# Graph layers: gathers written out one by one, 32 row slots in the first edge pass, and softmax denominators computed with 128-column weights

## The chip, the cores and the metric

The kernel runs on one core of one Trainium2 chip. The metric is the device time of one launch in microseconds. TensorE is the matrix engine, VectorE, ScalarE and GpSimd are the others that compute, and SyncE starts most of the transfers. In the rows they are PE (with PEld for its weight loads), DVE, ACT, POOL and SP.

## What is computed

A graph of N = 3125 nodes (256 features) and E = 53125 edges, sorted by destination, passes through one attention layer (8 heads of 32) and five layers of message passing. The parts that carry the time:

```python
def _L0_gnn_ref(...):
    x_l = (x @ W_l + b_l).reshape(n, H, C)
    x_r = (x @ W_r + b_r).reshape(n, H, C)
    x_j = x_l[src]
    g = jax.nn.leaky_relu(x_r[dst] + x_j, NEG_SLOPE)
    alpha = jnp.einsum('ehc,hc->eh', g, att) + jnp.log(edge_attr)[:, None]
    ex = jnp.exp(alpha - jax.ops.segment_max(alpha, dst)[dst])
    denom = jax.ops.segment_sum(ex, dst)
    out = jax.ops.segment_sum(x_j * (ex / (denom[dst] + 1e-16))[..., None], dst)
    return out.reshape(n, H * C) + bias

def _L1_gnn_ref(...):
    dinv = (out_degree(row) + 1) ** -0.5
    for l in range(5):
        xl = h @ W[l] + b[l]
        ee = edge_attr @ We[l] + be[l]
        msg = dinv[row] * dinv[col] * jax.nn.relu(xl[row] + ee)
        conv = segment_sum(msg, col) + jax.nn.relu(xl + root[l]) / deg
        h = batch_norm(conv) (relu, but for the last layer) + h

x = layernorm(x + L0(x)); x = layernorm(x + L1(x))
```

## The kernel before, in words

Edges are worked on in 416 tiles of 128 (NT = 416), in 26 rounds (KT) of 16 (NC). An edge sits on a partition. The program is a row of blocks; within a block each engine runs its own loop and the engines meet at semaphores only. The helper `pipelined(eng, stages, count, width)` writes one engine's loop: each stage has a lead in tiles, and a loop body holds `width` tiles.

**Tables.** The first blocks write `x_l_rows` and `xr_table` to HBM and turn the edge lists into `src_idx` (128 x 416 row numbers, one column for each tile), `dst_rel` (an edge's destination less the tile's first destination) and the tiles' bases.

**First edge pass** (the block of L534 to L663). GpSimd gathers 128 rows of `x_l_rows` for each tile by an indirect DMA into one of 16 slots of `xg` (L215). The row numbers of a gather must stand at a fixed address inside GpSimd's loop, so VectorE copies them, four columns at a time, from `src_idx` to `idx` (L221 for the first ones, `refill`, L629, for the rest); GpSimd waits for that copy at every fourth gather. SyncE loads 128 rows of `xr_table` for each tile (L542). TensorE turns the one-hot matrix of destinations (L550) and sums both row sets (L560, L562) and, after a leaky ReLU on ScalarE and VectorE, makes the 8 scores (L573). ScalarE stores each group of four slots to `x_l_stash` (L605), and `refill` waits for that store before the slots are used again.

**Softmax block** (L666 to L780): segment maxima by scans on VectorE, exponentials in `scores`; GpSimd clears `acc` and `den`.

**Second edge pass** (the block of L787 to L912). SyncE loads `x_l_stash` back (L804) and the edge features (L809, L813). GpSimd multiplies rows by their exponentials (L792), which VectorE has copied to `ex_g` in groups of four tiles (L884). TensorE multiplies the weighted rows with the one-hot matrix `S` (L841, two matmuls, 128 weight columns each) and the exponentials with it (L843, one matmul with 8 weight columns, 8 output rows); in float32 each matmul is two loads and two passes in the trace. It also turns the edge features once for all layers (L828), which ScalarE copies out and stores (L856, L858). `S` comes from VectorE for every fourth tile (L892) and from ScalarE for three of four (L864, L871). VectorE adds the sums to `acc` (L900) and the denominators to `den` (L903, 8 partitions).

**Layer norm, then five layers.** In each layer 25 tiles of a table are computed and stored (L1143, L1249), then GpSimd gathers 416 times (L1125), again through `idx`, which VectorE fills (`next_indices`, L225). TensorE makes the edge term (L1151) and the sums (L1160), VectorE adds the rows (L1272) and the sums (L1291), ScalarE makes the message (L1195). A batch norm closes each layer.

```python
        def gathers(pool, table, idx_ready, arrived):
            with pool.Fori(0, KT) as k:
                for g in range(NG):
                    for c in range(g * G, g * G + G):
                        if c == g * G:
                            wait_apart(pool, idx_ready, k * NG + g + 1)
```

Of the kernel before, what the change touches and what calls it, by code (L numbers as in the profile page):

```python
# [25 lines left out]
ALU = mybir.AluOpType  # L26
# [4 lines left out]
P = 128  # L31
N, E, D, ED, H, C, L = 3125, 53125, 256, 128, 8, 32, 5
HALVES = D // P
# [11 lines left out]
G = 4  # L45
# [42 lines left out]
def program(nc, x, src, dst, edge_attr, edge_weight, W_l, b_l, W_r, b_r, att, bias,  # L88
# [3 lines left out]
    with ctx:  # L92
# [39 lines left out]
        src_idx = sb("src_idx", [P, NT + NC], I32)  # L132
# [11 lines left out]
        idx = sb("idx", [P, NC], I32)  # L144
# [7 lines left out]
        ex_g = sb("ex_g", [P, NG, H, G])  # L152
# [54 lines left out]
        def gathers(pool, table, idx_ready, arrived):  # L207

            with pool.Fori(0, KT) as k:
                for g in range(NG):  # L210
                    for c in range(g * G, g * G + G):
                        if c == g * G:

                            wait_apart(pool, idx_ready, k * NG + g + 1)
                        pool.indirect_dma_start(xgd[:, c, :], None, table,  # L215
                                                bass.IndirectOffsetOnAxis(ap=idx[:, c:c + 1], axis=0)
                                                ).then_inc(arrived[g], 16)

        def first_indices(idx_ready, groups=NG):
            for g in range(groups):  # L220
                nc.vector.tensor_copy(idx[:, g * G:g * G + G], src_idx[:, g * G:g * G + G]).then_inc(idx_ready, 1)  # L221

        def next_indices(k, g, idx_ready):

            nc.vector.tensor_copy(idx[:, g * G:g * G + G],  # L225
                                  src_idx[:, ds((k + 1) * NC + g * G, G)]).then_inc(idx_ready, 1)

# [11 lines left out]
        aidx_ready, axg_in = sem("aidx_ready"), [sem(f"axg_in{g}") for g in range(NG)]  # L239
# [4 lines left out]
        stash_out = [ring_sem(f"stash_out{g}", 16) for g in range(NG)]  # L244
# [11 lines left out]
        b_S_act, b_mm, b_acc = ring_sem("b_S_act", G - 1), ring_sem("b_mm", NC), ring_sem("b_acc")  # L256
        bex_ready = sem("bex_ready")
# [11 lines left out]
        cidx_ready, cxg_in = sem("cidx_ready"), [sem(f"cxg_in{c}") for c in range(NC)]  # L269
# [162 lines left out]
        with nc.Block() as block:  # L432
# [29 lines left out]
            def _(dve):  # L462
# [30 lines left out]
                nc.vector.tensor_copy(src_idx[:, NT:NT + NC], src_idx[:, 0:NC])  # L493
# [33 lines left out]
        acc_flat = acc[:].rearrange("p a n -> p (a n)")  # L527
        xr_ring = acc_flat[:, 0:NC * D].rearrange("p (s d) -> p s d", s=NC)
        S_a = scoresT[:, 0:S_RING * P // 2].bitcast(BF16).rearrange("p (s n) -> p s n", s=S_RING)
        ST_a = scoresT[:, S_RING * P:2 * S_RING * P].rearrange("p (s n) -> p s n", s=S_RING)  # L530
        with nc.Block() as block:
            @block.gpsimd
            def _(pool):
                gathers(pool, x_l_rows, aidx_ready, axg_in)  # L534
# [10 lines left out]
            def _(pe):  # L545
                def turn(k, c):
# [6 lines left out]
                def sums(k, c):  # L553
# [3 lines left out]
                    pe.wait_ge(axg_in[c // G], 16 * G * (k + 1))  # L557
                    o = ps[2 + c % RING]
                    for a in range(HALVES):
                        nc.tensor.matmul(o[:, a * P:a * P + P], xgd[:, c, a * P:a * P + P], ident[:],  # L560
# [5 lines left out]
                def score(k, c):  # L566
# [11 lines left out]
                def histogram(k, c):  # L578
# [8 lines left out]
                pipelined(pe, [(5, turn), (3, sums), (0, score), (0, histogram)])  # L587

            @block.scalar
            def _(act):  # L590
                def onehot_T(k, c):
# [5 lines left out]
                def fifth(k, c):  # L597
# [3 lines left out]
                def keep_rows(k, c):  # L601
                    if c % G == G - 1:
                        g = c // G
# [775 lines left out]
```

## Times and profile before

| | us |
|---|---|
| median of 3 runs | 4166.89 (4162.51 to 4177.31) |
| the profiled execution, own time | 4174.88 |
| its span | 4173.2 |
| TensorE busy, share of the span | 3482.4 (83%) |
| VectorE busy | 3034.4 (73%) |
| GpSimd busy | 2762.0 (66%) |
| ScalarE busy | 1763.0 (42%) |

The span runs from the first instruction to the last. Busy is the time in which an engine had an instruction at work; starting a DMA from GpSimd counts as busy there. TensorE's matmuls overlap, so that a high share says less than the distance from one start to the next. The granted clock is 1.00 where TensorE has its full 2.4 GHz and 0.50 where it has 1.2 GHz.

### The profile page before, as it was taken

How to read it: one execution, taken by the hardware profiler on the slowest of the kernel's cores; microseconds unless marked ns; L12 is line 12 of the kernel's file. 1: busy time of each engine (PE TensorE's matmuls, PEld its weight loads, DVE VectorE, ACT ScalarE, POOL GpSimd, SP SyncE). 2: the span in 40 equal slices, each digit the busy share in tenths (PEclk: the TensorE clock that was granted, in tenths of full speed). 3: DMA queues.
4: the chain of work that ended last, by engine and by line, in shares of the span. 5: the costliest groups of instructions: out<-in, count | busy, mean ns of one | idle time of the engine just before them, and what ended most of it. 6: DMA issues, size and time to landing. Idle time of an engine off the chain costs nothing.

```text
span 4173.2 us, 105800 instructions
## 1 busy us (share of the span) xinstructions
PE 3482.4 (83%) x22515; PEld 2784.9 (67%) x22515; DVE 3034.4 (73%) x9850; ACT 1763.0 (42%) x4157; POOL 2762.0 (66%) x3022
## 2 busy tenths in 40 slices
PE   5889987799997888878888878888788888788885
PEld 4889987566666666666666656666566666566663
DVE  3565556777776777777787767887778788688886
ACT  3343333455542444443444434444444444344444
POOL 1776665455545777766777757777577777577774
PEclk8998887899988999989999999999999999899997
DMA  4998885577743555545555535555455555355553
GB/s 130 295 294 261 263 269 183 180 246 249 245 158 95 157 156 154 157 119 153 157 157 157 156 120 157 156 158 156 126 151 156 157 157 158 117 157 157 157 155 99
DMA packets 392893, 718.62 MB, mean 172 GB/s; under 512 B 69166, under 2 KB 205308, under 8 KB 392713
## 3 DMA queue, kind: packets, MB, share of 16 engines
q0 software_dynamic: 120992, 330.73, 27.8%
q1 hardware_dynamic: 241065, 304.71, 23.4%
q10 hardware_dynamic: 30784, 82.59, 5.1%
q8 instruction: 20, 0.33, 0.0%
q14 instruction: 32, 0.26, 0.0%
HBM read 609.56 MB, written 108.20 MB: 172 GB/s over the span
## 4 chain that ended last, share of the span: by engine, by line
POOL 27%; issue 18%; DMA 10%; PE 6%; DVE 5%; ACT 1%; DVEq 1%; POOLq 1%; ACTq 0%
POOL xg L1125 27%; DMA xg<-gcn_table,idx 10%; PE ps L1143 3%; PE ps L1160 2%; PE ps L1151 1%; DVE ring_a L1272 1%; DVE idx L225 1%; DVE acc L1317 1%; DVE acc L1291 1%; ACT ring_b L1195 0%; PE ps L1169 0%; ACT xg L1210 0%; DVEq L203 0%; POOLq L1121 0%; DVE S L1263 0%
## 5 line engine op out<-in xcount | busy, mean ns | idle before, releaser
L1125 POOL DMA_INDIRECT xg<-gcn_table,idx x2080 | 1977.8, 951 | 716.0 <-issue 667.9
L1160 PEld LDWEIGHTS ps<-S,ring_b 128*128 128x128 f32 x8320 | 1149.6, 192 | 910.9 <-ACT ring_b L1195 577.8
L1195 ACT ACTIVATE ring_b<-ring_a,dinv_src 128x256 f32<-128x256 f32 x2080 | 1056.1, 508 | 1626.6 <-DVE ring_a L1272 1626.0
L1160 PE MATMUL ps<-S,ring_b 128*128 128x128 f32 x8320 | 1390.9, 290 | 419.8 <-ACT ring_b L1195 331.3
L1151 PE MATMUL ps<-conv,attr_in 128*128 128x256 f32 x4160 | 1250.5, 383 | 2.6 <-DVE bwd_max L1249 2.6
L1272 DVE TENSOR_TENSOR ring_a<-ps,xg 128x256 f32<-128x256 f32 x2080 | 873.5, 420 | 281.5 <-DMA xg<-gcn_table,idx 265.9
L1291 DVE TENSOR_TENSOR acc<-acc,ps 128x256 f32 x2080 | 861.1, 414 | 178.3 <-PE ps L1160 168.2
L1151 PEld LDWEIGHTS ps<-conv,attr_in 128*128 128x128 f32 x4160 | 636.3, 193 | 5.4 <-DVE bwd_max L1249 4.6
L1263 DVE TENSOR_SCALAR S<-iota_f,dst_rel 128x128 f32<-128x128 f32 x2080 | 632.8, 304 | 4.7
L215 POOL DMA_INDIRECT xg<-x_l_rows,idx x416 | 409.5, 984 | 223.2 <-issue 114.7
L792 POOL TENSOR_TENSOR xg<-xg,ex_g 128x256 f32<-128x256 f32 x416 | 253.3, 640 | 231.0 <-DVE ex_g L884 181.0
L562 PE MATMUL ps<-conv,acc 128*128 128x128 f32 x1664 | 334.8, 298 | 0.0
L560 PE MATMUL ps<-ident,xg 128*128 128x128 f32 x832 | 249.5, 300 | 66.8 <-DMA xg<-x_l_rows,idx 64.7
L622 DVE TENSOR_TENSOR ring_a<-ps,fifths 128x256 f32<-128x256 f32 x416 | 174.9, 421 | 173.0 <-ACT fifths L599 172.2
L841 PE MATMUL ps<-S,xg 128*128 128x128 f32 x1664 | 286.9, 295 | 5.4 <-POOL xg L792 5.4
L562 PEld LDWEIGHTS ps<-conv,acc 128*128 128x128 f32 x1664 | 287.0, 216 | 0.0
L594 ACT CAST conv<-ps 128x128 f32<-128x128 bf16 x416 | 110.8, 266 | 385.6 <-PE ps L550 379.6
L841 PEld LDWEIGHTS ps<-S,xg 128*128 128x128 f32 x1664 | 218.5, 191 | 72.0 <-issue 39.8
L900 DVE TENSOR_TENSOR acc<-acc,ps 128x256 f32 x416 | 175.0, 421 | 125.7 <-PE ps L843 114.0
L573 PEld LDWEIGHTS ps<-att_w,ring_a 128*128 128x128 f32 x1664 | 245.0, 212 | 0.0
L573 PE MATMUL ps<-att_w,ring_a 128*128 128x8 f32 x1664 | 231.9, 248 | 0.0
L560 PEld LDWEIGHTS ps<-ident,xg 128*128 128x128 f32 x832 | 126.0, 151 | 75.0 <-issue 37.1
(199 smaller groups left out, 3095.5 us busy)
## 6 DMA issues: line engine op xcount, KB each, us to landing
attr_in<-attr_T SPq DMA_DIRECT2D x520, 256.0 KB
acc<-xr_table SPq DMA_DIRECT2D x416, 128.0 KB
x_l_stash<-xg ACTq DMA_DIRECT2D x104, 512.0 KB
xg<-x_l_stash SPq DMA_DIRECT2D x104, 512.0 KB, 3.3
xg<-gcn_table,idx POOLq DMA_INDIRECT x2080, 3.2
attr_T<-attr_out ACTq DMA_DIRECT2D x104, 256.0 KB, 2.6
attr_in<-in_edge_attr SPq DMA_DIRECT2D x78, 256.0 KB, 3.6
gcn_table<-bwd_max SPq DMA_DIRECT2D x125, 128.0 KB
```

The source lines that it names most:

```text
L215: pool.indirect_dma_start(xgd[:, c, :], None, table, bass.IndirectOffsetOnAxis(ap=idx[:, c:c + 1], axis=0)).then_inc(arrived[g], 16)
L560: nc.tensor.matmul(o[:, a * P:a * P + P], xgd[:, c, a * P:a * P + P], ident[:], start=True, stop=False, is_transpose=True)
L562: last = nc.tensor.matmul(o[:, a * P:a * P + P], xr_ring[:, c, a * P:a * P + P], ST_a[:, c % S_RING, :], start=False, stop=True)
L573: last = nc.tensor.matmul(ps[6 + c // 8][:, c * H:c * H + H], ring_a[:, c % RING, a * P:a * P + P], att_w[:, a, :], start=(a == 0), stop=( ...
L841: nc.tensor.matmul(o[:, a * P:a * P + P], xgd[:, c, a * P:a * P + P], S[:, c % RING, :], start=True, stop=True)
L1125: pool.indirect_dma_start(xgd[:, c, :] if l else xg[:, c, :], None, gcn_table if l else gcn0_table, bass.IndirectOffsetOnAxis(ap=idx[:, c: ...
L1151: nc.tensor.matmul(ps[c % RING][:, 0:D], attr_in[:, c // G, c % G, :], We_all[:, l, :], start=True, stop=True).then_inc(c_ee, 1)
L1160: last = nc.tensor.matmul(o[:, a * P:a * P + P], ring_b[:, c % RING, a * P:a * P + P], S[:, c % RING, :], start=True, stop=True)
L1195: nc.scalar.activation(ring_b[:, c % RING, :], ring_a[:, c % RING, :], ACT.Relu, scale=dinv_src[:, ds(k * NC + c, 1)]).then_inc(c_msg, 1)
L1263: nc.vector.tensor_scalar(S[:, c % RING, :], iota_f[:], dst_rel[:, ds(k * NC + c, 1)], None, ALU.is_equal)
L1272: nc.vector.tensor_tensor(ring_a[:, c % RING, :], ps[c % RING][:, 0:D], xgd[:, c, :] if l else xg[:, c, 0:D], ALU.add).then_inc(c_sum, 1)
L1291: nc.vector.tensor_tensor(to, to, halves(RING + c % 2, P), ALU.add).then_inc(c_acc, 1)
```

## The change

**Gathers.** All gathers are written out, 416 in the first pass and 416 in each layer, and read their row numbers from `src_idx` itself. `idx` and the copies at L221, L225 and L629 are gone. A gather waits for its own slot: in the first pass for the sums that read it (`gx_done`) and, at the first of a group of four, for the group's store; in the layers for the addition that read it (`c_sum`).

**Slots.** `acc`, a third plane for `den` / `dinv_b` behind it, and thereby room for 16 more slots of rows in that memory, are one tensor `sums_den`. The first pass uses 32 slots, and both passes' loops hold 32 tiles.

**Denominators.** VectorE copies all 16 x 8 exponentials of a round at once to one of two rows of `ex_rows`, tile by tile, with 120 zero columns behind them. The matmul takes 128 columns beginning at the tile's own 8, so its output has 128 rows, of which the first 8 are the denominators. They lie beside the sums in PSUM, and one VectorE addition of 128 x 384 adds them to `sums_den`.

**One-hots of the second pass.** VectorE makes every second one, from a copy of `iota_f` in PSUM; ScalarE makes the other half.

```diff
-        acc = sb("acc", [P, HALVES, NP])
+        sums_den = sb("sums_den", [P, HALVES + 1, NP + 2])
+        acc = sums_den[:, 0:HALVES, 0:NP]
-        dinv_b = sb("dinv_b", [P, NP + 2])
+        dinv_b = sums_den[:, HALVES, :]
-        ex_g = sb("ex_g", [P, NG, H, G])
+        ex_rows = sb("ex_rows", [P, 2, 2 * P - H])
...
             def _(pool):
-                gathers(pool, x_l_rows, aidx_ready, axg_in)
+                for n in range(NT):
+                    slot = n % TWO
+                    if n >= TWO:
+                        pool.wait_ge(gx_done, n - TWO + 1 + NC)
+                    if n >= TWO and n % G == 0:
+                        pool.wait_ge(stash_out[slot // G], 16 * (n // TWO))
+                    pool.indirect_dma_start(xg_rows(slot), None, x_l_rows,
+                                            bass.IndirectOffsetOnAxis(ap=src_idx[:, n:n + 1], axis=0)
+                                            ).then_inc(rows_in_xg[slot // G], 16)
...
-                    nc.tensor.matmul(ps[c % RING][0:H, D:D + P], ex_g[:, c // G, :, c % G],
+                    nc.tensor.matmul(o[:, D:D + P], ex_rows[:, cc // NC, c * H:c * H + P],
                                      S[:, c % RING, :], start=True, stop=True).then_inc(b_mm, 1)
...
-                    if c % G == 0:
-                        g = c // G
-                        wait_apart(dve, b_mm, G * (k * NG + g) + G)
+                    if c == 0:
+                        wait_apart(dve, b_mm, k * NC + NC)
                         nc.vector.tensor_copy(
-                            ex_g[:, g, :, :],
-                            scores[:, ds(k * P, P)].rearrange("p (h c) -> p h c", h=H)[:, :, c:c + G]
-                        ).then_inc(bex_ready, 1)
+                            ex_rows[:, cc // NC, 0:P].rearrange("p (c h) -> p h c", h=H),
+                            scores[:, ds(k * P, P)].rearrange("p (h c) -> p h c", h=H)).then_inc(bex_ready, 1)
...
-                    if c % G == 0:
-                        wait_apart(dve, b_mm, k * NC + c + 1 + NC - RING)
-                        nc.vector.tensor_scalar(S[:, c % RING, :], iota_f[:], dst_rel[:, ds(k * NC + c, 1)], None,
+                    if c % 2 == 0:
+                        wait_apart(dve, b_mm, k * NC + c + 1 + TWO - RING)
+                        nc.vector.tensor_scalar(S[:, c % RING, :], iota_ps, dst_rel[:, ds(k * NC + c, 1)], None,
...
-                    to = acc[:, :, ds(base_of[c], P)]
-                    nc.vector.tensor_tensor(to, to, halves(c % RING, P),
-                                            ALU.add)
-                    to = den[:, ds(base_of[c], P)]
-                    nc.vector.tensor_tensor(to, to, ps[c % RING][0:H, D:D + P],
-                                            ALU.add).then_inc(b_acc, 1)
+                    to = sums_den[:, :, ds(base_of[c], P)]
+                    nc.vector.tensor_tensor(to, to, ps[c % RING][:, 0:D + P].rearrange("p (a n) -> p a n", n=P),
+                                            ALU.add).then_inc(b_acc, 1)
...
-                    with pool.Fori(0, KT) as k:
-                        for c in range(NC):
-                            if c % G == 0:
-                                wait_apart(pool, cidx_ready, (l * KT + k) * NG + c // G + 1)
-                            pool.indirect_dma_start(xgd[:, c, :] if l else xg[:, c, :], None,
-                                                    gcn_table if l else gcn0_table,
-                                                    bass.IndirectOffsetOnAxis(ap=idx[:, c:c + 1], axis=0)
-                                                    ).then_inc(cxg_in[c], 16)
+                    for t in range(NT):
+                        n, c = l * NT + t, t % NC
+                        if n >= NC:
+                            pool.wait_ge(c_sum, n - NC + 1 + RING)
+                        pool.indirect_dma_start(xgd[:, c, :] if l else xg[:, c, :], None,
+                                                gcn_table if l else gcn0_table,
+                                                bass.IndirectOffsetOnAxis(ap=src_idx[:, t:t + 1], axis=0)
+                                                ).then_inc(rows_in_xg[c], 16)
...
-                        if c % G == G - 1:
-                            next_indices(k, g, cidx_ready)
```

TensorE's order in the second pass, from the loop's first tile on. Before:

```order
L837 ISA [waits b_S_dve]
L841 MATMUL ps0<-S,xg 128x128 [waits b_acc,b_ready]
L841 MATMUL ps0<-S,xg 128x128
L843 MATMUL ps0<-S,ex_g 8x128
L825 ISA
L828 MATMUL ps4<-ident,attr_in 128x128 [waits bat_copy,bat_in0]
```

and with the change:

```order
L840 ISA [waits b_S_dve]
L844 MATMUL ps0<-S,xg 128x128 [waits b_acc,b_ready]
L844 MATMUL ps0<-S,xg 128x128
L846 MATMUL ps0<-S,ex_rows 128x128
L827 ISA
L828 ISA [waits bat_in0]
L830 MATMUL ps4<-ident,attr_in 128x128 [waits bat_copy]
```

Nothing moved on TensorE: the third matmul of a tile has 128 weight columns in place of 8.

VectorE's order in the second pass's loop. Before:

```order
L898 REGISTER_ALU [waits b_mm]
L900 ISA [waits b_acc]
L900 TENSOR_TENSOR acc<-acc,ps 128x2x128
L903 REGISTER_ALU
L903 TENSOR_TENSOR dinv_b<-dinv_b,ps 8x128
```

and with the change:

```order
L905 REGISTER_ALU [waits b_mm]
L907 ISA [waits b_acc]
L907 TENSOR_TENSOR sums_den<-sums_den,ps 128x3x128
L898 ISA [waits b_mm,consts]
L898 TENSOR_SCALAR S<-ps,dst_rel 128x128
```

One addition stands where two stood, and a one-hot (L898) comes after every second one.

GpSimd's order in a layer's gathers. Before, a loop body of this, four times over:

```order
L1125 DMA xg<-gcn_table,idx 128x256 [waits cidx_ready,consts]
L1125 DMA xg<-gcn_table,idx 128x256 x3
L231 REGISTER_ALU
```

and with the change, for a whole layer:

```order
L1137 DMA xg<-gcn_table,src_idx 128x256 [waits c_sum] x415
```

The loop and its registers are gone, and each gather has a wait of its own.

## Rows read from the trace of the kernel before

**Rows 1.** The page: the span's chain and the costliest group (chain: shares of the span)

```profile
POOL 27%; issue 18%; DMA 10%; PE 6%; DVE 5%; ACT 1%; DVEq 1%; POOLq 1%; ACTq 0%
...
L1125 POOL DMA_INDIRECT xg<-gcn_table,idx x2080 | 1977.8, 951 | 716.0 <-issue 667.9
```

**Rows 2.** Timeline of POOL, second layer (start us, us, what, [idle before])

```profile
1892.72 0.97 POOL L1125 DMA_INDIRECT xg<-gcn_table,idx  x1 [15.19 <-issue]
...
1905.26 0.95 POOL L1125 DMA_INDIRECT xg<-gcn_table,idx  x1 [0.30 <-DVE idx L225]
...
2412.44 0.95 POOL L1125 DMA_INDIRECT xg<-gcn_table,idx  x1 [0.30 <-issue]
...
2460.06 0.96 POOL L1125 DMA_INDIRECT xg<-gcn_table,idx  x1 [15.03 <-issue]
```

**Rows 3.** Timeline of POOL, first pass: first gather, a held one, last gather

```profile
101.65 1.03 POOL L215 DMA_INDIRECT xg<-x_l_rows,idx  x1 [37.94 <-DVE idx L221]
...
418.86 0.95 POOL L215 DMA_INDIRECT xg<-x_l_rows,idx  x1 [3.42 <-DVE idx L629]
...
695.48 0.95 POOL L215 DMA_INDIRECT xg<-x_l_rows,idx  x1 [0.30 <-issue]
```

**Rows 4.** Stretches: core, busy us of PE, PEld, DVE, ACT, POOL; clock, DMA share, GB/s

```profile
101.00:702.00 601.00, 533.74 (x4947) 525.39 (x4948) 350.20 (x1218) 229.02 (x830) 409.55 (x416) 0.89 0.84 272
300.00:350.00 50.00, 43.74 (x463) 42.72 (x461) 31.87 (x112) 21.17 (x77) 37.39 (x39) 1.00 0.93 298
```

**Rows 5.** Timeline of PEld, first pass: two tiles at the low clock, two at full

```profile
680.66 0.97 PEld L573 LDWEIGHTS ps<-att_w,ring_a 128*128 128x128 f32 x4
...
682.72 0.97 PEld L573 LDWEIGHTS ps<-att_w,ring_a 128*128 128x128 f32 x4
...
687.49 0.53 PEld L573 LDWEIGHTS ps<-att_w,ring_a 128*128 128x128 f32 x4
...
688.58 0.30 PEld L573 LDWEIGHTS ps<-att_w,ring_a 128*128 128x128 f32 x2
```

**Rows 6.** Stretch of the second pass, columns as in rows 4

```profile
770.00:1190.00 420.00, 420.00 (x2769) 288.39 (x2768) 301.94 (x990) 243.38 (x692) 242.40 (x399) 1.00 0.75 247
```

**Rows 7.** Timeline of PEld, second pass: two tiles and the next turn

```profile
900.25 0.42 PEld L828 LDWEIGHTS ps<-ident,attr_in 128*128 128x128 f32 x4 [0.21 <-issue]
900.63 0.53 PEld L841 LDWEIGHTS ps<-S,xg 128*128 128x128 f32 x4
901.28 0.11 PEld L843 LDWEIGHTS ps<-S,ex_g 128*8 128x8 f32 x2
901.60 0.52 PEld L841 LDWEIGHTS ps<-S,xg 128*128 128x128 f32 x4 [0.21 <-issue]
...
904.49 0.42 PEld L828 LDWEIGHTS ps<-ident,attr_in 128*128 128x128 f32 x4 [0.21 <-issue]
```

**Rows 8.** Timeline of PEld, second layer

```profile
1907.31 0.52 PEld L1160 LDWEIGHTS ps<-S,ring_b 128*128 128x128 f32 x4 [0.85 <-ACT ring_b L1195]
1907.75 0.30 PEld L1151 LDWEIGHTS ps<-conv,attr_in 128*128 128x128 f32 x2
```

**Rows 9.** Groups of the second pass, 780 to 1190 us

```profile
L792 POOL TENSOR_TENSOR xg<-xg,ex_g 128x256 f32<-128x256 f32 x386 | 235.2, 640 | 175.6 <-DVE ex_g L884 175.6
L841 PEld LDWEIGHTS ps<-S,xg 128*128 128x128 f32 x1544 | 201.6, 190 | 61.3 <-issue 36.3 <-POOL xg L792 25.0
L900 DVE TENSOR_TENSOR acc<-acc,ps 128x256 f32 x387 | 162.8, 421 | 108.9 <-PE ps L843 97.9
...
L903 DVE TENSOR_TENSOR dinv_b<-dinv_b,ps 8x128 f32 x387 | 104.2, 269 | 0.0
...
L892 DVE TENSOR_SCALAR S<-iota_f,dst_rel 128x128 f32<-128x128 f32 x97 | 59.0, 608 | 0.0
...
L843 PEld LDWEIGHTS ps<-S,ex_g 128*8 128x8 f32 x772 | 42.5, 97 | 46.5
```

More of the change, by code:

```diff
@@ L237, in program @@
         gt_out = [ring_sem(f"gt_out{q}", 32) for q in range(2)]
-        aidx_ready, axg_in = sem("aidx_ready"), [sem(f"axg_in{g}") for g in range(NG)]
+        rows_in_xg = [sem(f"rows_in_xg{i}") for i in range(NC)]
         rows_moved = [sem(f"rows_moved{c}") for c in range(NC)]
@@ L243, in program @@
         gx_done = ring_sem("gx_done", NC)
-        stash_out = [ring_sem(f"stash_out{g}", 16) for g in range(NG)]
+        stash_out = [sem(f"stash_out{g}") for g in range(2 * NG)]
         asc_copied = ring_sem("asc_copied", 2)
@@ L524, in _, with xg_rows, tile_of @@
                 link(nc.vector.memset(counts[:], 0.0))
-        acc_flat = acc[:].rearrange("p a n -> p (a n)")
+        acc_flat = sums_den[:].rearrange("p a n -> p (a n)")
         xr_ring = acc_flat[:, 0:NC * D].rearrange("p (s d) -> p s d", s=NC)
+        xg_more = acc_flat[:, NC * D:2 * NC * D].rearrange("p (s d) -> p s d", s=NC)
+        TWO = 2 * NC
+        def xg_rows(c, n=1):
+            side, first = (xgd, c) if c < NC else (xg_more, c - NC)
+            return side[:, first:first + n, :].rearrange("p s d -> p (s d)")
+        def tile_of(k, c):
+            return 2 * k + c // NC, c % NC
         S_a = scoresT[:, 0:S_RING * P // 2].bitcast(BF16).rearrange("p (s n) -> p s n", s=S_RING)
@@ L545, in _, with turn @@
             def _(pe):
-                def turn(k, c):
+                def turn(kk, cc):
+                    k, c = tile_of(kk, cc)
                     n = k * NC + c
@@ L576, in score, with histogram @@
                     last.then_inc(asc_done, 1)
-                def histogram(k, c):
+                def histogram(kk, cc):
+                    k, c = tile_of(kk, cc)
                     if c == 12:
@@ L586, in _, with onehot_T @@
                 pe.wait_ge(ident_done, 1)
-                pipelined(pe, [(5, turn), (3, sums), (0, score), (0, histogram)])
+                pipelined(pe, [(5, turn), (3, sums), (0, score), (0, histogram)], NT, TWO)
             @block.scalar
             def _(act):
-                def onehot_T(k, c):
+                def onehot_T(kk, cc):
+                    k, c = tile_of(kk, cc)
                     act.wait_ge(aT_done, of(k * NC + c))
@@ L708, in _ @@
                 nc.gpsimd.memset(acc[:], 0.0)
[L709 removed]
+                nc.gpsimd.memset(dinv_b[:, 0:NP], 1e-16)
             @block.vector
@@ L821, in _, with turn @@
             def _(pe):
-                def turn(k, c):
+                def turn(kk, cc):
+                    k, c = tile_of(kk, cc)
                     if c % G == 1:
```

158 lines of the change are left out of this document (76 added, 82 removed).

## The prediction

> **What bounds the kernel now.** I read the page's chain and groups first, then the timeline of GpSimd in a layer and in the first pass, then stretches with clock and DMA share, and last TensorE's weight loads one by one in the passes.
>
> The layers are bound by the gathers. The chain is made of GpSimd and of "issue" [rows 1], and the timeline shows why: from the first gather of the second layer at 1892.72 to its last at 2412.44 lie 415 steps, 1.252 us each, 0.95 of work and 0.30 of pause [rows 2]. The pause is 0.30 before a gather that waited for a copied index and before one that waited for nothing. So neither the copy nor the wait is what GpSimd pays for.
>
> In the first pass the gathers start at 101.65 and 695.48, that is 593.8 us for 415 steps or 1.431 each [rows 3]. At the layers' pace it would be 520. Part of the difference is gathers that are held, such as the one that waited 3.42 us for `refill`. Three resources lie close together here. A tile takes TensorE 1.09 us at the full clock (687.49 to 688.58) and 2.06 at the low one (680.66 to 682.72) [rows 5]; the mean granted clock of the pass is 0.89 [rows 4], so 22% of it, 132 us, is at 1.2 GHz. While TensorE needs 2.06 it falls behind, the 16 slots fill, and GpSimd is held; afterwards TensorE, at 1.09 against 1.25, cannot win back what GpSimd lost. And the DMA engines are busy 0.93 of a good stretch, at 298 GB/s [rows 4].
>
> The second pass is bound by TensorE: 420 of 420 us busy, at clock 1.00 [rows 6]. Four tiles and one turn of edge features take 904.49 - 900.25 = 4.24 us [rows 7], 1.06 a tile, 441 us for 416. Inside a tile the four loads of L841 and what follows take 0.65 (900.63 to 901.28), and the two of the narrow matmul 0.32 with an idle of 0.21 behind them. In a layer the same four loads and matmuls with 128 columns take 0.44 when a 128-column load follows (1907.31 to 1907.75) [rows 8]: 0.11 each. So going to 8 columns and back costs 0.96 - 6 x 0.11 = 0.30 us a tile. Loads and matmuls do not overlap across that border.
>
> **The change, part by part.** *The layers.* Copies go from VectorE, which here waits for gathers, so nothing that ends last gets shorter: 0. The wait that each gather gains is for a slot freed 16 tiles earlier; the pause with a wait is 0.30 as without [rows 2]: 0. Queued behind it on GpSimd are only the later gathers, and TensorE and VectorE wait for those as now. What code without a loop costs or gives, no row shows. I bound it by a sixth of the pause, 0.05 us a gather, on either side, which is 104 us for 2080; since the pause is the same with a wait, without one and over a loop's end, I take 0.
>
> *The first pass.* It now has 32 slots, GpSimd waits for its own slot only, and no copy behind other VectorE work stands between. What is left as bounds: the gathers, 415 x 1.252 = 520 us; TensorE, 132 / 2.06 = 64 tiles at the low clock and 352 x 1.09 = 384 us for the rest, together 516, and some 15 for the histogram's matmuls that I put on top by judgement; the DMA engines, 128 KB of gathered rows, 128 KB of `xr_table` and 128 KB stored for each tile, 393216 bytes, at 298 / 0.93 = 320 GB/s, 1.23 us a tile or 511 us. Three bounds within 20 us of each other do not overlap perfectly even with 32 slots; I take 544, a gain of **50**. The gain lies between 74 (the gathers alone) and 15 (low-clock phases as long and DMA as full as now, only the index waits gone). If the low clock comes near the end of the pass, up to 32 tiles are queued for TensorE, and that is late next.
>
> *The second pass, TensorE.* With 128 columns throughout, four tiles are 24 loads at 0.11 and a turn of 0.38 (900.25 to 900.63): 3.02 us, 0.755 a tile, 314 us. *VectorE.* The two additions of 0.421 and 0.269 become one of 384 columns; 128 columns more cost 0.15, so 0.57. A one-hot for every second tile, between 0.27 and its present 0.608 [rows 9], adds 0.14 to 0.30, the copy of exponentials, once in 16 tiles, next to nothing: 0.71 to 0.87. That is close to TensorE, not above it by much; the copy of `iota_f` in PSUM should hold it near the low end. *ScalarE*, busy 243 of 420 [rows 6], loses a third of its one-hots: hidden. *GpSimd* needs 0.61 to 0.64 a tile [rows 9] and no longer waits for `ex_g`, since `ex_rows` is filled 12 tiles ahead. *DMA.* Rows read back, features in and features out are 262144 bytes a tile. The share was 0.75 at 247 GB/s [rows 6], so 329 GB/s when full: 0.797 us a tile, above TensorE. **The DMA engines take over as the bound.** They never ran above 0.93 in the pass before; at that share it is 0.857 a tile, 357 us. Against 441 that is a gain of **84**. Both ends: 127 if TensorE alone bounds, 40 if VectorE's one-hots stay at 0.608 and DMA, VectorE and TensorE get in each other's way at 0.965 a tile.
>
> Here the Trainium skill speaks otherwise. In "DMA: Bandwidth & Descriptors", section Specifications, it gives some 358 GB/s of HBM to one core and 435 for the fabric. By 358 the pass would need 0.73 us a tile and TensorE would be the bound, and the sum would be 43 us lower. No stretch of this trace reaches more than 298, so I stay with the measured ratio.
>
> *The rest.* The wider clearing of `den` on GpSimd runs beside VectorE's scans; `sums_den` changes only addresses elsewhere. The start of a layer (from 2412.44 to the next gather, at 2460.06, 47.6 us [rows 2]) is not touched. 0.
>
> **Sum.** 50 + 84 = 134. The profiled execution took 4174.9: 4041. The median of the runs lies 8 below that execution, so the forecast is **4033 us**, 3.2% faster.
>
> **The rivals.** *More than that:* the gathers alone bound the first pass (74) and TensorE the second (127): 4175 - 201 - 8 = 3966. For it: fewer held gathers mean a steadier TensorE, and a steadier TensorE keeps its clock. Against it: DMA shares would be 0.98 and above.
>
> *Only one pass gains:* full DMA queues starve TensorE in the second pass, its clock falls, and at half clock four tiles take twice 3.02 us, 1.51 a tile. The clock was 1.00 there only with TensorE never idle [rows 6]; the first pass, busy 534 of 601, has 0.89 [rows 4]. At a share x of low clock a tile costs 0.857 + 0.65 x; x = 0.3 takes back 81 us. Then 4175 - 50 - 3 - 8 = 4114.
>
> *The wide loads are paid for* (slower). A load of 8 columns took 97 ns and one of 128 took 190 [rows 9]. If TensorE, busy 420 of 420, cannot hide them, the second pass gains no transition and pays 832 x 93 ns = 77 us. With 50 from the first pass the kernel comes to 4175 + 27 - 8 = 4194. It decides as soon as a wide load costs over 0.06 us that a narrow one does not. Against it: in rows 8 four such loads with their matmuls pass in 0.44, and the load of 0.19 is hidden there. The Trainium skill has a rule that would bear it out: "TensorE: Matmul & The Clock Gate", section LDWEIGHTS, has the time of a load grow with its columns alone.
>
> *Written-out code does nothing for the gathers or harms them.* At 0.05 us a gather more, 125 us over 2496, nearly all the gain is gone: 4158. I see no row for it.
>
> **How the numbers follow.** Forecast 0.58 (3995 to 4075), more than that 0.18, one pass only 0.15, paid loads 0.04, slower gathers 0.05. The range of 8 in 10 takes the forecast's own, most of the better case and half of the weaker: 3962 to 4112. A change of 0.3%, 12.5 us, is about what a measurement of this kernel can tell from none. Faster 0.92 (the first three), same 0.03 and slower 0.05 share the last two.
>
> **What the profile of the changed kernel should show.** Layers: gather starts 1.25 us apart and about 567 us from one layer's first gather to the next's. First pass: no pause over 2 us on GpSimd outside low-clock phases, and first to last gather in 520 to 570 us. Second pass: the narrow group's 0.21 of idle gone, a DMA share of 0.9 or more, TensorE waiting for rows or features, and 340 to 375 us in all. I am wrong if the two wide loads start over 0.13 apart and TensorE is busy throughout at 1.0 us a tile, if TensorE's clock in the second pass falls under 0.9, or if the step of gathers in a layer is not 1.25.

## The result and the profile after

The changed kernel took **4002.35 us** (median of 4 runs, 4000.93 to 4003.80), and the kernel before, run beside it, 4169.2 (4 runs, 4162.51 to 4177.31): a ratio of **0.9599**, 95% interval 0.9581 to 0.9617. The forecast was 4033 with a range of 3962 to 4112. The profiled execution took 4003.8 us, 171 less than that of before.

Where the 171 us lie, read from the first and the last instruction of each stage in the two traces:

| stage, from and to | before | after | difference | forecast |
|---|---|---|---|---|
| first pass, first gather to TensorE's last product | 604.1 | 551.5 | 52.6 | 50 |
| from there to the first product of the second pass | 59.5 | 58.0 | 1.5 | 0 |
| second pass, first to last product | 444.1 | 332.5 | 111.6 | 84 |
| from there to the first gather of a layer | 107.6 | 103.6 | 4.0 | 0 |
| first to last gather of the five layers | 2800.0 | 2798.9 | 1.1 | 0 |

These sum to 170.8. The two rows at 0 that came to 1.5 and 4.0 are not followed further. The forecast took the median to lie 8 us below the profiled execution, and it lies 1.5 below, which gives back 6.5 of the 37 us that the stages gained beyond it.

**Layers.** GpSimd's timeline in the second layer, to be held against [rows 2] (start in us, duration, what, and in brackets the idle time before it):

```profile
1722.11 0.97 POOL L1137 DMA_INDIRECT xg<-gcn_table,src_idx  x1 [14.84 <-DMA gcn_table<-bwd_max]
...
2241.32 0.95 POOL L1137 DMA_INDIRECT xg<-gcn_table,src_idx  x1 [0.30 <-issue]
...
2288.53 0.96 POOL L1137 DMA_INDIRECT xg<-gcn_table,src_idx  x1 [15.00 <-DMA gcn_table<-bwd_max]
```

415 steps in 519.2 us are 1.251 each, against 1.252 before; the pause is 0.30 with a wait on each gather. From this layer's first gather to the next's it is 566.4 us, against 567.3 before. The page's chain and its group of gathers look different all the same:

```profile
DMA 24%; POOL 12%; DVE 11%; issue 10%; PE 8%; DVEq 4%; ACT 2%; ACTq 0%; POOLq 0%
...
L1137 POOL DMA_INDIRECT xg<-gcn_table,src_idx x2080 | 1976.6, 950 | 713.2 <-issue 428.9
```

POOL fell from 27% of the chain to 12% [rows 1], while its group has the same busy time, the same mean and the same idle time. Each gather now names another wait as its releaser, so the chain runs over other engines. That is how it is attributed, not what bounds.

**First pass.** GpSimd's timeline: first gather and last.

```profile
101.56 1.03 POOL L529 DMA_INDIRECT xg<-x_l_rows,src_idx  x1 [37.92 <-POOLq L410]
...
637.18 0.95 POOL L529 DMA_INDIRECT sums_den<-x_l_rows,src_idx  x1 [0.30 <-issue]
```

415 steps in 535.6 us, 1.291 each. Counted over all of them, no step (from one gather's start to the next's) is longer than 2.1 us, where before there were 20, the one in [rows 3] among them. The pauses say it more plainly. Before, 32 of the 415 pauses were longer than 0.35 us and held GpSimd for 58.6 us beyond the usual 0.30; now the longest of all is 0.31. That is the whole gain of 58 us between first and last gather. What is left above the layers' pace, 16 us, is mostly gathers that themselves took longer: 37 of 416 took over 1.05 us, 11.8 us more than the usual 0.95 in all. The kernel before had 29 of them with 11.5 us, so this is not new. The stretch of the pass (length; busy us of PE, PEld, DVE, ACT and POOL; clock, DMA share, GB/s):

```profile
101.00:646.00 545.00, 496.72 (x4914) 489.84 (x4915) 339.15 (x1108) 227.32 (x823) 410.06 (x416) 0.94 0.91 299
```

The clock is 0.94 against 0.89 [rows 4], so the low clock fell from some 132 us to 65 (137 and 69 by the unrounded shares).

**Second pass.** The stretch in its middle, columns as above, and TensorE's weight loads one by one:

```profile
730.00:1000.00 270.00, 268.44 (x2381) 266.24 (x2380) 225.34 (x534) 159.66 (x426) 198.87 (x341) 1.00 1.00 330
```

```profile
901.22 0.47 PEld L830 LDWEIGHTS ps<-ident,attr_in 128*128 128x128 f32 x4
901.66 0.53 PEld L844 LDWEIGHTS ps<-S,xg 128*128 128x128 f32 x4
902.11 0.30 PEld L846 LDWEIGHTS ps<-S,ex_rows 128*128 128x128 f32 x2
902.33 0.53 PEld L844 LDWEIGHTS ps<-S,xg 128*128 128x128 f32 x4
...
904.34 0.47 PEld L830 LDWEIGHTS ps<-ident,attr_in 128*128 128x128 f32 x4
```

From one turn to the next it is 904.34 - 901.22 = 3.12 us, 0.78 a tile, against 4.24 before [rows 7]. The four loads of L844 pass in 0.45 where they took 0.65, and the two of L846 in 0.22 where the narrow ones took 0.32. The DMA engines are at a share of 1.00 and 330 GB/s, the very figure that the forecast took for their limit, and TensorE is busy 268 of 270 us. Which of the two bounds can't be read from this row: two experiments below (*dma_more*, *dma_more2*) tell.

### The profile page after: what moved, and what is told of

Read it like the earlier page. It is cut to its first block, busy times and chain, and to the rows that moved or that the text cites. A ratio compares the mean times of both kernels' runs of the same rounds, so it can differ in the third digit from the quotient of the medians.

```text
span 4002.1 us, 100845 instructions
## 1 busy us (share of the span) xinstructions
PE 3330.2 (83%) x22515; PEld 2781.0 (69%) x22515; DVE 2945.3 (74%) x8830; ACT 1702.2 (43%) x3949; POOL 2750.0 (69%) x3022
## 4 chain that ended last, share of the span: by engine, by line
DMA 24%; POOL 12%; DVE 11%; issue 10%; PE 8%; DVEq 4%; ACT 2%; ACTq 0%; POOLq 0%
DMA xg<-gcn_table,src_idx 24%; POOL xg L1137 12%; DVE ring_a L1283 5%; PE ps L1172 3%; PE ps L1155 3%; DVE sums_den L1300 2%; DVEq L203 2%; PE ps L1163 2%; DVE S L1274 1%; ACT ring_b L1207 1%; DVE sums_den L1326 1%; PE ps L1181 1%; DVEq L1300 0%; DVEq L1274 0%; ACT xg L1222 0%
## 5 line engine op out<-in xcount | busy, mean ns | idle before, releaser
L1137 POOL DMA_INDIRECT xg<-gcn_table,src_idx x2080 | 1976.6, 950 | 713.2 <-issue 428.9
L1300 DVE TENSOR_TENSOR sums_den<-sums_den,ps 128x256 f32 x2080 | 860.3, 414 | 187.1 <-PE ps L1172 178.1
L793 POOL TENSOR_TENSOR xg<-xg,ex_rows 128x256 f32<-128x256 f32 x416 | 243.2, 616 | 132.7 <-DMA xg<-x_l_stash 116.0
L561 PE MATMUL ps<-conv,sums_den 128*128 128x128 f32 x1664 | 316.5, 286 | 0.0
L529 POOL DMA_INDIRECT xg<-x_l_rows,src_idx x208 | 205.3, 987 | 101.0 <-issue 48.8
L907 DVE TENSOR_TENSOR sums_den<-sums_den,ps 128x384 f32 x416 | 229.3, 551 | 61.5 <-PE ps L846 37.0
L561 PEld LDWEIGHTS ps<-conv,sums_den 128*128 128x128 f32 x1664 | 270.2, 204 | 0.0
L844 PE MATMUL ps<-S,xg 128*128 128x128 f32 x1664 | 257.0, 277 | 6.7 <-POOL xg L793 5.3
L529 POOL DMA_INDIRECT sums_den<-x_l_rows,src_idx x208 | 204.7, 984 | 63.4 <-issue 45.1
L844 PEld LDWEIGHTS ps<-S,xg 128*128 128x128 f32 x1664 | 220.4, 193 | 9.5 <-POOL xg L793 7.1
L1155 PE MATMUL ps<-conv,hT 128*128 128x256 f32 x500 | 118.7, 403 | 59.0 <-DVE hT L1254 58.3
```

The lines of the kernel that those rows point to most:

```text
L529: pool.indirect_dma_start(xg_rows(slot), None, x_l_rows, bass.IndirectOffsetOnAxis(ap=src_idx[:, n:n + 1], axis=0)).then_inc(rows_in_xg[sl ...
L561: last = nc.tensor.matmul(o[:, a * P:a * P + P], xr_ring[:, c, a * P:a * P + P], ST_a[:, c % S_RING, :], start=False, stop=True)
L793: nc.gpsimd.tensor_tensor(rows, rows, ex_rows[:, cc // NC, c * H:c * H + H].unsqueeze(2).to_broadcast([P, H, C]), ALU.mult).then_inc(b_rea ...
L1137: pool.indirect_dma_start(xgd[:, c, :] if l else xg[:, c, :], None, gcn_table if l else gcn0_table, bass.IndirectOffsetOnAxis(ap=src_idx[: ...
L1300: nc.vector.tensor_tensor(to, to, halves(RING + c % 2, P), ALU.add).then_inc(c_acc, 1)
```

## The experiments

Each is an edit of the changed kernel unless it says otherwise. The table has medians (4 runs each, 10 for *w64*, 2 for *half_parts*) and the ratio to the kernel before, run beside it.

| run | us (lowest to highest) | ratio, 95% interval |
|---|---|---|
| w8 | 4110.37 (4107.80 to 4111.47) | 0.987, 0.9818 to 0.9922 |
| w64 | 4131.83 (4127.64 to 4137.30) | 0.9921, 0.9895 to 0.9947 |
| before_wide | 4086.95 (4074.81 to 4091.39) | 0.9798, 0.9759 to 0.9838 |
| dma_more | 4006.43 (3997.47 to 4010.11) | 0.9626, 0.9589 to 0.9663 |
| dma_more2 | 4015.28 (4011.42 to 4018.74) | 0.9639, 0.9603 to 0.9674 |
| iota_sb | 4010.86 (4001.25 to 4014.93) | 0.9636, 0.9585 to 0.9687 |
| quarter | 4007.53 (4004.04 to 4009.84) | 0.9614, 0.9576 to 0.9652 |
| two_adds | 4024.46 (4017.27 to 4025.53) | 0.9652, 0.9613 to 0.9690 |
| slots16 | 4028.03 (4021.71 to 4029.83) | 0.9676, 0.9625 to 0.9727 |
| slots32_copy | 4002.51 (3999.54 to 4019.67) | 0.9619, 0.9578 to 0.9660 |
| layer_loop | 4006.15 (4004.66 to 4010.43) | 0.9626, 0.9590 to 0.9662 |
| half_parts | 3926.91 (3922.87 to 3930.96) | 0.9424, 0.9378 to 0.9470 |

The kernel before spread more in these runs (4137 to 4187) than the changed one did, and each ratio carries that. Differences between variants are therefore taken between their medians; 12 us is again the bound of what counts, and the stage in the trace decides below it. How far a stage varies by itself can be told from the variants that leave it alone: the second pass, from first to last weighed tile, took 327.3 to 328.8 us in the changed kernel, *slots16*, *slots32_copy*, *layer_loop* and *half_parts*; the first pass, from first to last gather, took 533.2 to 538.6 us in the eleven kernels with 32 slots.

### w8 and w64: the number of weight columns

```diff
-                    nc.tensor.matmul(o[:, D:D + P], ex_rows[:, cc // NC, c * H:c * H + P],
+                    nc.tensor.matmul(o[0:8, D:D + P], ex_rows[:, cc // NC, c * H:c * H + 8],
```

and the same with 64. The rest of the banks' third plane is cleared once at the start, so that the addition of 384 columns stays.

> The changed kernel (4002) with one edit back: the third matmul of a tile in the second pass takes 8 weight columns and writes 8 rows; the single addition of 128 x 384 stays, the rows beyond 8 are zeros. Theory: the way to 8 columns and back costs TensorE 0.30 us a tile, so four tiles take 4.2 us again in place of 3.16, the DMA share falls to 0.75, and the kernel comes to 4105 to 4120. Rival: the gain of the second pass came from VectorE's single addition, its one-hots and exponentials made ahead, not from the columns: 4002 to 4020.

> As w8, but 64 weight columns and 64 rows in place of 8. Theory that the border between two column counts costs, whatever they are: as w8, 4105 to 4120. Rival that the cost goes with how narrow the load is: about half of it, near 4050. Second rival, that 64 columns count as wide: 4002.

With 8 columns the kernel is 108 us slower, 0.26 a tile, as the theory had it. TensorE's loads:

```profile
901.03 0.52 PEld L844 LDWEIGHTS ps<-S,xg 128*128 128x128 f32 x4 [0.22 <-POOL xg L793]
901.67 0.10 PEld L846 LDWEIGHTS ps<-S,ex_rows 128*8 128x8 f32 x2
901.99 0.52 PEld L844 LDWEIGHTS ps<-S,xg 128*128 128x128 f32 x4 [0.22 <-issue]
```

The tile is back at 0.96: 0.64 for the wide part and 0.32 for the narrow one, with the idle that stood in [rows 7] (0.21 there, 0.22 here). Against 0.67 in the changed kernel the border costs 0.29; the forecast had 0.30. The 8 columns lie side by side here and were four apart in the kernel before, so their layout isn't the reason. With 64 columns it costs more, not less, which none of the three expectations had:

```profile
901.03 0.52 PEld L844 LDWEIGHTS ps<-S,xg 128*128 128x128 f32 x4 [0.17 <-POOL xg L793]
901.67 0.19 PEld L846 LDWEIGHTS ps<-S,ex_rows 128*64 128x64 f32 x2
```

0.64 again for the wide part, and 0.37 (900.66 to 901.03) for the other. The releaser named behind the idle time changes with the run and explains nothing, since the idle time is the same with "issue". So it is not how narrow the load is that costs, but that its width is another one than its neighbour's.

The starts of the single loads between 780 and 1000 us show why 64 columns are dearer than 8. A wide load starts 0.11 us after a wide one. At a border it is 0.31, on the way to the narrow pair and on the way back, with 8 columns and with 64: two borders, 0.40 us more. Inside the narrow pair it is 0.01 with 8 columns and 0.06 with 64, in place of 0.11. The pair thus gives back 0.10 or 0.06, and 0.30 or 0.34 are left; the tiles measured 0.29 and 0.34. Fewer columns do make a load shorter (0.09 us with 8, 0.13 with 64, 0.19 with 128), but two borders take more than that saves. Why a border costs 0.20 isn't shown, and narrow loads throughout were not tried: the fast case here is 128 beside 128.

### before_wide: the columns alone

The kernel before, with only this edited (`ex_g` laid out tile by tile, with zeros behind it; its two additions, index copies and 16 slots stay):

```diff
-                    nc.tensor.matmul(ps[c % RING][0:H, D:D + P], ex_g[:, c // G, :, c % G],
+                    nc.tensor.matmul(ps[c % RING][:, D:D + P], ex_g[:, c // G, c % G * H:c % G * H + P],
```

> The kernel before with one edit: its third matmul in the second pass takes 128 weight columns (the exponentials of the group's tiles, then zeros), and everything else of that pass stays: two additions, one-hots three of four on ScalarE, exponentials copied in groups of four. Theory that the borders alone bound the pass: TensorE at 0.78 us a tile, 110 us less, 4055 to 4065. Rival that VectorE (0.42 + 0.27 + 0.15 + 0.04 = 0.88 us a tile) and ScalarE then bound it and the other edits are needed: 0.88 to 0.95 a tile, 50 to 75 us less, 4090 to 4120.

From the first weighed tile to the last (L792, 416 tiles) the pass took 359.5 us, where it took 434.9 in the kernel before and 327.4 in the changed one. The columns alone are thus worth 75 of 107 us. At 0.87 a tile it lies between the two expectations, nearer to the rival's. The stretch, and what was waited for in 250 us of the pass (total, times, longest):

```profile
790.00:1050.00 260.00, 237.27 (x2093) 234.20 (x2093) 207.29 (x749) 177.89 (x519) 174.32 (x298) 1.00 0.93 300
```

```profile
POOL xg L792 <- DVE ex_g L884: 51.2, 51, 2.3
...
PEld ps L841 <- POOL xg L792: 25.6, 18, 2.0
PE ps L841 <- DVE S L892: 22.7, 18, 1.9
```

With the border gone TensorE has slack, 237 of 260, and waits for work that VectorE hands out late: exponentials through GpSimd, and one-hots. The change's other edits in this pass are what brings the remaining 32 us.

### two_adds and quarter: VectorE's share

*two_adds* puts the denominators' own addition back:

```diff
-                    to = sums_den[:, :, ds(base_of[c], P)]
-                    nc.vector.tensor_tensor(to, to, ps[c % RING][:, 0:D + P].rearrange("p (a n) -> p a n", n=P),
-                                            ALU.add).then_inc(b_acc, 1)
+                    to = acc[:, :, ds(base_of[c], P)]
+                    nc.vector.tensor_tensor(to, to, halves(c % RING, P),
+                                            ALU.add)
+                    to = den[:, ds(base_of[c], P)]
+                    nc.vector.tensor_tensor(to, to, ps[c % RING][0:H, D:D + P],
+                                            ALU.add).then_inc(b_acc, 1)
```

> The changed kernel, but VectorE adds the sums (2 x 128 columns) and the denominators (8 rows of 128) in two additions again. Weight columns stay at 128. What the columns left over of the second pass's gain (about 32 us) needs an explanation. Theory: it is VectorE. In the pass before, the two additions took 0.421 and 0.269; with a one-hot for every second tile (0.345) and the exponentials VectorE then needs 0.421 + 0.269 + 0.173 + 0.027 = 0.89 us a tile against TensorE's 0.78, so VectorE is the bound: about 0.89 to 0.92 a tile, 370 to 383 us for the pass, the kernel 38 to 52 us slower than the changed one (4040 to 4054), VectorE busy over 0.97 of the pass, TensorE waiting for it. Rival: the rest of the gain came from the exponentials, which are copied 16 tiles at once and 12 ahead, and from nothing of VectorE's sums; then the additions overlap as before and the kernel is within 12 us of the changed one (3990 to 4015).

*quarter* gives VectorE every fourth one-hot in place of every second, and ScalarE the other three (of the edit, VectorE's line):

```diff
-                    if c % 2 == 0:
+                    if c % G == 0:
```

> The changed kernel, but VectorE makes only every fourth one-hot of the second pass and ScalarE the other three, as in the kernel before. Theory: with a single addition there is room, and the split no longer matters. VectorE would need 0.551 + 0.086 + 0.027 = 0.66 us a tile and ScalarE 0.75 x (0.395 + 0.387) + 0.586 / 4 = 0.73, both under TensorE's 0.78: 3998 to 4010, the second pass at 0.79 a tile. Rival: ScalarE at 0.73 of 0.78 cannot keep up, since its copy of the turned features waits for TensorE and holds up the one-hots behind it: 0.83 or more a tile, 4017 or above, TensorE waiting for S from L877.

*two_adds* is 22 us slower in the median; first to last weighed tile take 343.5 us against 327.4, so 16 of the 32 are the single addition. It lies between the two expectations, and the theory failed in its sum. Stretch and groups (busy us, mean ns, idle before them):

```profile
730.00:1000.00 270.00, 257.46 (x2270) 254.08 (x2269) 229.42 (x832) 152.15 (x406) 190.50 (x326) 1.00 0.96 315
```

```profile
L907 DVE TENSOR_TENSOR sums_den<-sums_den,ps 128x256 f32 x324 | 133.0, 410 | 40.5 <-PE ps L846 24.2 <-DVE sums_den L910 1.8
L910 DVE TENSOR_TENSOR sums_den<-sums_den,ps 8x128 f32 x325 | 87.5, 269 | 0.1
L898 DVE TENSOR_SCALAR S<-ps,dst_rel 128x128 f32<-128x128 f32 x162 | 53.8, 332 | 0.0
L890 DVE COPY ex_rows<-conv 128x128 f32 x21 | 6.2, 294 | 0.0
```

The four groups add up to 280.5 us, yet VectorE was busy 229.4 of 270: instructions that follow each other directly overlap in the records, and means must not be added to get an engine's load. VectorE was at 0.85, not at its limit. TensorE waited 8.8 us for its one-hots and 3.7 for weighed rows where the changed kernel waits 0.4 and 0.2. That engines at similar loads hold each other up now and then would explain it; it isn't shown.

*quarter* came out as the theory had it: 327.4 became 329.0 us, within 0.2 of the pass's own spread. With a single addition the split of the one-hots doesn't matter. So 16 of the 32 us stay; of these, *iota_sb* below points to some 6 for the numbers in PSUM, and the rest has no experiment of its own. The 51.2 us that GpSimd waited for exponentials in *before_wide* point to their copy once in 16 tiles; that is an argument, not shown.

### dma_more and dma_more2: is the DMA share of 1.00 a limit?

*dma_more* reads 128 KB more of `x_l_stash` for each group of four tiles, into memory that the pass doesn't use; *dma_more2* twice that. Of the edit of *dma_more*:

```diff
+                        sp.wait_ge(more_in[g], 16 * (k + 1))
+                        sp.dma_start(stage[:, g // 2, g % 2 * D:g % 2 * D + D],
+                                     x_l_stash[ds(k * NG + g, 1), :, 0:D].rearrange("k p e -> (k p) e")
+                                     ).then_inc(more_in[g], 16)
```

> The changed kernel with one more transfer for every four tiles of the second pass: 128 KB of x_l_stash are read once more into memory that nothing uses there. Theory that the DMA engines bound that pass at 0.797 us a tile: 12.5% more bytes cost 12.5% of 331 us, 35 to 42 us: 4037 to 4044. Rival that TensorE's 3.0 to 3.1 us per four tiles bounds it and the DMA share of 0.99 is only near: under 10 us, below 4012.

> The changed kernel with 256 KB more read for every four tiles of the second pass, 25% more bytes, into memory that nothing uses there. After dma_more (12.5% more at no cost, 366 GB/s) the theory is that TensorE bounds the pass at 0.78 us a tile and the DMA share of 1.00 is no limit: 412 GB/s would keep that pace. If it holds, 4002 to 4012. Rival: there is a limit just above 366 GB/s: at 375 the pass takes 0.874 us a tile, 34 us more, 4035 or above.

The stretch of each, *dma_more* first:

```profile
730.00:1000.00 270.00, 265.83 (x2349) 262.60 (x2347) 221.73 (x524) 157.05 (x420) 195.37 (x336) 1.00 1.02 366
```

```profile
790.00:1050.00 260.00, 258.05 (x2204) 247.72 (x2203) 208.06 (x492) 147.74 (x394) 183.53 (x315) 1.00 1.07 397
```

At 330 GB/s the share was 1.00. With more to move it was 1.02 at 366 GB/s, and the pass took 0.798 a tile against 0.789: 331.0 us, 2 above the pass's own spread, and 4 us in the kernel's median, where the theory that the DMA engines bind wanted 35 to 42. Only with the second portion is there a ceiling. The rate is 397 GB/s in each of four slices between 790 and 1000 us, a load of `x_l_stash` took 8.2 us to land in place of 5.6 (*dma_more*), the tile took 0.826, and the kernel 13 us more. **So the changed kernel's second pass is bound by TensorE, and the DMA engines had 20% left** (397 / 330). Neither figure that was expected of *dma_more2* was met exactly: the ceiling lies above the rival's and shows only at this load.

### iota_sb: where the one-hots' row of numbers lies

```diff
-                        nc.vector.tensor_scalar(S[:, c % RING, :], iota_ps, dst_rel[:, ds(k * NC + c, 1)], None,
+                        nc.vector.tensor_scalar(S[:, c % RING, :], iota_f[:], dst_rel[:, ds(k * NC + c, 1)], None,
```

> The changed kernel with VectorE's one-hots of the second pass made from iota_f in SBUF and not from its copy in PSUM. Theory: they take about 0.6 us each while GpSimd multiplies, not 0.345, VectorE needs 0.55 + 0.30 = 0.85 us a tile and becomes the bound above the 0.79 of DMA and TensorE: 4015 to 4035. Rival: hidden under DMA and TensorE, 4002.

A one-hot took 421 ns from SBUF and 345 from PSUM, the tile 0.804 against 0.789, 6 us over the pass. That is more than the pass's own spread, while the kernel's runs overlap with those of the changed one. Each second tile has a one-hot, so 0.038 us a tile more work showed as 0.015 more time: over half of it is hidden. The expected 0.6 us an instruction didn't come.

### slots16 and slots32_copy: slots or written-out gathers?

*slots16* keeps the written-out gathers and goes back to 16 slots in the first pass. *slots32_copy* keeps 32 slots and goes back to a loop with copied indices:

```diff
-                for n in range(NT):
...
+                with pool.Fori(0, KT // 2) as kk:
+                    for slot in range(TWO):
+                        if slot % G == 0:
+                            wait_apart(pool, aidx_ready, kk * 2 * NG + slot // G + 1)
```

> The changed kernel with 16 row slots in the first pass, gathers still written out without copies. Theory: the slots make the gain of that pass, since GpSimd is held again when TensorE has its low clock, gaps over 2 us come back and the pass takes 35 to 45 us longer: 4037 to 4047. Rival: it was the wait for index copies behind other VectorE work, and the slots matter little: 4002 to 4010.

> The changed kernel with 32 slots in the first pass, but its gathers in a loop with index copies on VectorE and a wait at every fourth gather, as before. slots16 (written out, 16 slots) took the first gathers from 593.8 to 554.5 us, the change as a whole to 535.6. Theory that 32 slots give GpSimd enough room for either kind of wait: 535 to 545 us, kernel 4002 to 4015. Rival that the copies behind other VectorE work cost what slots do not cover: 560 or more, kernel over 4025.

First gather to last, in us:

| first pass | 16 slots | 32 slots |
|---|---|---|
| loop with copied indices | 593.8 (before), 584.9 (before_wide) | 535.5 (slots32_copy) |
| written out, own waits | 554.5 (slots16) | 535.6 (changed kernel) |

With 16 slots the written-out gathers are worth 30 to 39 us; with 32 slots they are worth nothing, and 32 slots alone bring all of the gain. The two edits are not two terms of a sum but two ways to the same end: GpSimd isn't held while TensorE is behind. *slots16* still has 7 steps over 2.1 us; pauses over 0.35 us hold it for 12.1 us in all, so the gaps came back as its theory had it, but the pass took 19 us longer and not 35 to 45. With 32 slots, looped or written out, there is no such pause in any run.

The clock is no measure of this. In the eleven traces with 32 slots the low clock took between 31 us (*dma_more*) and 80 (*w64*) from first to last gather, and the gathers took 533.2 and 538.6 in these two. *slots16* lay inside that range, at 76. With 16 slots and copied indices it was 137 (before) and 116 (before_wide).

### layer_loop and half_parts: what a gather costs in the layers

*layer_loop* goes back to the loop of 16 gathers with copied indices in the layers alone. *half_parts* lets layers 2 to 5 gather 64 of the 128 rows of a tile, and so leaves half of their gathering out:

```diff
-                        pool.indirect_dma_start(xgd[:, c, :] if l else xg[:, c, :], None,
+                        rows = P // 2 if l else P
+                        pool.indirect_dma_start(xgd[0:rows, c, :] if l else xg[:, c, :], None,
...
-                                                bass.IndirectOffsetOnAxis(ap=src_idx[:, t:t + 1], axis=0)
+                                                bass.IndirectOffsetOnAxis(ap=src_idx[0:rows, t:t + 1], axis=0)
```

> The changed kernel with the five layers' gathers in a loop again, index copies on VectorE and a wait at every fourth gather as before. Theory that neither written-out code nor the copies change GpSimd's 1.25 us a gather: 4000 to 4005. Rival that either did help a layer: over 4010.

> The changed kernel with 64 of 128 rows gathered for each tile of layers two to five; the other 64 partitions keep old rows, so this leaves half of the gathering out. If GpSimd's 1.25 us a gather goes with the rows, the step is about 0.6 to 0.8 us and another engine bounds those layers (TensorE at 0.88, VectorE near it): 4 x 416 x 0.3 = 500 us less, about 3500. Rival, the time is the same for each instruction: 4002.

With the loop, first to last gather of the layers take 2797.6 us against 2798.9: written-out code costs and gives nothing. With half the rows GpSimd's timeline is

```profile
1902.32 0.90 POOL L1138 DMA_INDIRECT xg<-gcn_table,src_idx  x1 [0.30 <-issue]
```

1.208 a step in the mean over the second layer. Half the rows and half the bytes save 0.04 of 1.25 us, 75 us in the kernel, where the theory wanted 500 and the rival 0: the rival holds but for that. The layers are bound by the number of gather instructions, and hardly by what they bring.

## Why the forecast held, and where it did not

**Layers, 0 us.** Right, and for the reason given: the pause of 0.30 doesn't depend on what a gather waits for. The bound of 0.05 us a gather for written-out code was not needed; *layer_loop* measured 1.3 us over 2080 gathers, under 0.001 each.

**First pass, 50 us; it was 52.6.** The size was right, and the mechanism (32 slots, fewer held gathers) too, but two things behind the 544 us were not. The low clock was put at 132 us as before, and it fell to 65, so by the forecast's own formula TensorE needs 65 / 2.06 = 32 tiles at the low clock and 384 x 1.09 = 419 us for the rest, 484 with both and 499 with the histogram's 15, not 531. The DMA engines' 511 us come from the division of rate by share that failed in the second pass; at *dma_more2*'s 397 GB/s they would be 412 (an estimate, as no run loads them further in the first pass). There is one near bound then, the gathers, and not three. The traces bear that out: the low clock varied from 31 to 80 us and the gathers by 5. They took 535.6 rather than 520, mostly because 37 of them took longer themselves, as 29 had in the kernel before: the forecast took the layers' pace for them. The allowance for an imperfect overlap of three bounds happened to have the size of that, which was luck. And the term gave no part to either edit; the runs give all of it to the slots.

**Second pass, 84 us; it was 112.** The border's 0.30 a tile was right (0.29 by *w8*), the opposite of "the wide loads are paid for", and TensorE's 0.755 a tile was near the 0.78 that the loads show (the turn takes 0.44 between wide loads, not 0.38). The step that failed is "The DMA engines take over as the bound": the term was mis-sized at 0.857 us a tile, with 0.789 measured. It divided 247 GB/s by the share of 0.75 and took 329 as what the engines can do. At 330 the share did read 1.00, and yet *dma_more* moved 366 and *dma_more2* 397. The share at 0.93 as a practical limit had no ground either. So two signs that the forecast named for this pass did not come: it wanted 340 to 375 us and TensorE waiting for rows or features, and it was 332.5 with TensorE idle for 1.6 of 270 us. The Trainium skill, in "DMA: Bandwidth & Descriptors", section Specifications, would have had TensorE as the bound and the sum 43 us lower, and in that the trace agrees with it. Its 358 GB/s is no ceiling here, with 397 measured on the one core that runs; "HBM Reference" of the Trainium skill, section Specifications (TRN2), says that a core streaming alone gets well above its share, about 425.

VectorE's term, 0.71 to 0.87 a tile, was too high for the reason that *two_adds* shows: the sum of means counts overlapping records twice. In the changed kernel the means add up to 0.75 a tile (0.551, half of 0.345, and the copies), and VectorE is busy 225 of 270 us, 0.66 a tile.

**The rivals.** *More than that* would have been 3966: its half for the second pass came nearly true (127 against 112), its half for the first pass did not (74 against 53), as the gathers took longer and the last tiles' work behind the last gather grew from 10 to 16 us. *Only one pass gains* is out: the clock in the second pass is 1.00. *The wide loads are paid for* is out by *w8*: a wide load beside wide ones costs 0.11 us in the row, no more, though it lasts 0.19. *Written-out code harms the gathers* is out by *layer_loop*.

**What stays open.** Some 10 to 16 us of the second pass (exponentials copied 16 at a time, or how far ahead the engines may run) were not separated. Why a border between weight columns costs 0.20 us, why some gathers of the first pass take up to 1.5 us, and what the low clock's length hangs on was not tried. Apart from *half_parts*, which leaves out work, no variant was faster than the changed kernel by more than the runs' spread.

## What to carry to other kernels

When a small matmul stands between wide ones, give its weights the same number of columns, zeros included: a tile here took TensorE 0.67 us in place of 0.96. This was shown for a pair of narrow loads between 128-column ones. A high busy share of the DMA engines is no proof that they bound; give them more to move and see whether the time rises. Before two edits against one wait are added up, ask whether each alone removes it, for here the second one was worth nothing.

## What the runs showed of the hardware

- The DMA engines' busy share reads 1.00 at 330 GB/s, 1.02 at 366 and 1.07 at 397 GB/s, with plain transfers of 128 to 512 KB. Only the last was a ceiling.
- A border between weight columns costs with 64 columns as with 8: 1.01 us a tile and 0.96, against 0.67 without one. From one load's start to the next's it is 0.31 us across a border and 0.11 between 128-column loads.
- A gather of 128 rows of 1 KB keeps GpSimd for 0.95 us and one of 64 rows for 0.90, each with a pause of 0.30 behind it.
- VectorE's one-hot of 128 columns took 345 ns with the numbers in PSUM and 421 with them in SBUF.
